# A decoder's second attention: rows kept on chip, a new spread of the row factors, and a schedule across rounds

**Trace summary.** How to read it: one execution, slowest core, us unless ns; L and a number is a source line. 1 busy time by engine, 2 the same in 40 slices (tenths; PEclk the granted TensorE clock), 3 DMA queues, 4 the chain that set the end, 5 groups by cost and what they waited for, 6 DMA issues and landing times. The chain is left out here.

```text
span 1116.2 us, 19960 instructions
## 1 busy us (share of the span) xinstructions
PE 839.5 (75%) x6703; PEld 582.6 (52%) x6703; DVE 667.9 (60%) x1608; ACT 410.2 (37%) x1154; POOL 370.5 (33%) x583
## 2 busy tenths in 40 slices
PE   7898513999999999526088698796957303899997
PEld 4698411666666666325055475664735202455554
DVE  3477696444444453065033767557666697788887
ACT  2433231233333333212077656556510111344543
POOL 0200101344444444233054534254310371244442
PEclk9999655999999999859555557658575656899999
DMA  4000361366555432316914526302110301144441
GB/s 143 6 1 1 109 209 27 89 177 164 123 127 145 100 49 50 62 40 120 201 39 78 86 41 87 78 4 42 39 38 3 104 0 57 45 126 126 127 126 52
DMA packets 104202, 90.38 MB, mean 81 GB/s; under 512 B 58006, under 2 KB 92054, under 8 KB 103862
## 3 DMA queue, kind: packets, MB, share of 16 engines
q1 hardware_dynamic: 95094, 76.57, 26.7%
q0 software_dynamic: 9024, 12.71, 6.6%
HBM read 68.99 MB, written 19.14 MB: 79 GB/s over the span
## 5 line engine op out<-in xcount | busy, mean ns | idle before, releaser
L899 PE MATMUL ps<-e_w,e_xgt 128*128 x376 | 158.7, 545 | 1.4 <-ACT e_xgt L950 1.4
L1606 ACT ACTIVATE a_e<-ps,a_nmax 128x128 f32<-128x128 f32 (+1 forms) x256 | 104.4, 422 | 92.7 <-DVE a_nmax L1655 92.7
L1655 DVE TENSOR_REDUCE a_nmax<-ps 128x2 f32<-128x256 f32 (+1 forms) x128 | 65.4, 552 | 92.7 <-PE ps L1471 92.2
L264 PE MATMUL ps<-ident,xn 128*128 128x128 f32 x96 | 22.5, 402 | 120.6 <-DVE xn L246 113.0
L1483 PE MATMUL ps<-ident,a_e 128*128 128x128 f32 x384 | 87.6, 393 | 30.1 <-ACT a_et L1622 26.6
L848 POOL DMA_INDIRECT e_total<-e_y,e_ids x47 | 75.5, 1607 | 77.0 <-DMA e_total<-e_y,e_ids 39.7
L1875 POOL TENSOR_TENSOR e_wb<-e_staged,one 128x768 bf16<-128x768 f32 x48 | 71.6, 1495 | 88.6 <-PE ps L1968 88.6
L840 POOL DMA_INDIRECT e_xg<-e_rows,e_ids x47 | 48.8, 1038 | 133.0 <-DVE e_ids L1056 125.6
L920 PE MATMUL ps<-e_w,e_ht 128*128 x376 | 89.5, 381 | 1.3 <-ACT e_ht L959 0.8
L899 PEld LDWEIGHTS ps<-e_w,e_xgt 128*128 128x128 f32 x376 | 68.5, 192 | 40.8 <-issue 38.5
L1053 DVE COPY e_id_back<-ps 128x2 f32<-128x2 f32 x47 | 7.5, 159 | 135.3 <-PE ps L878 135.3
(11 more groups left out here) (267 smaller groups left out, 1733.9 us busy)
## 6 DMA issues: line engine op xcount, KB each, us to landing
e_staged<-in_e_w SPq DMA_DIRECT2D x48, 384.0 KB, 3.0
a_lt<-a_dqk SPq DMA_DIRECT2D x72, 128.0 KB, 6.0
e_w<-in_e_gate SPq DMA_DIRECT2D x16, 384.0 KB, 3.6
e_w<-in_e_up SPq DMA_DIRECT2D x16, 384.0 KB, 4.9
e_w<-in_e_down SPq DMA_DIRECT2D x16, 384.0 KB, 5.2
a_dqk<-a_qk SPq DMA_DIRECT2D x8, 512.0 KB, 7.7
a_de<-a_dg SPq DMA_DIRECT2D x16, 128.0 KB, 3.4
a_blk<-a_de SPq DMA_DIRECT2D x4, 512.0 KB, 4.0
```

Source lines behind the costliest of these rows:

```text
L899: last = pe.matmul(k.ps[:, 2 * (b % 2) + m, 0:H0], xgt[:, b % 2, c, :], w[:, bass.ds(expert_of[b] % W0RING, 1), at:at + H0].rearrange("p a ...
L1606: last = act.activation(e[:, at % 2, i, cols], bank[:, cols], ACT.Exp, bias=nmax[:, kind, head + i, t:t + 1], accum_out=den[:, kind, b % 2 ...
L1655: dve.tensor_reduce(nmax[:, kind, head:head + 2, t], pair[:, :, cols], AX.X, ALU.max, negate=True)\
```

**Starting point.**

- time, median of three runs (lowest to highest): 1121.86 us (1118.73 to 1122.36)
- the profiled execution: its own time: 1117.96 us
- the profiled execution: its span in the profile: 1116.2 us
- mean granted TensorE clock: 0.795
- busy: TensorE products, VectorE, ScalarE, GpSimd: 839.5, 667.9, 410.2, 370.5 us
- second attention: first and last mask product of its score steps: 559.3 and 811.0 us

**Reference program.**

```python
s = jnp.einsum('bihd,bjhd->bhij', k, k) * scale          # after rope on q and k
strict = idx[:, None] > idx[None, :]
e = jnp.where(strict, jnp.exp(s - m), 0.0)
p = e / jnp.where(denom == 0, 1.0, denom)
L = p * beta.transpose(0, 2, 1)[..., None]               # beta: one factor a row and head
A = L + jnp.eye(T)[None, None]
u = jax.scipy.linalg.solve_triangular(A, v.transpose(0, 2, 1, 3), lower=True)
sc = jnp.where(causal, jnp.einsum('bihd,bjhd->bhij', q, k) * scale, -jnp.inf)
attn = jax.nn.softmax(sc, axis=-1)
o = jnp.einsum('bhij,bhjd->bihd', attn, u).reshape(B, T, HID)
return o @ Wo
```

**Change tried.** The turned q and k of all batches lie in tiles that later hold the exponentials. The slots of batches 0 to 2 are loaded from there, those of batch 3 still through DRAM. The row factors go to the layouts of the blocks and of the solve by small TensorE products with slices of the identity and one VectorE copy, in place of a ScalarE copy and transfers through DRAM and across partitions. The order becomes one of steps counted from a batch's entry (a batch enters every 16): VectorE's part of the inverse takes one piece a step from step 17, the solve steps 27 to 34, which reach over the border of a round, attention 35 to 39, and the last addition 41. The last batch's half inverse runs on VectorE instead of GpSimd. Diagonal blocks leave and return in an order of their own in the queue. Each step adds two TensorE products of zeros, 384 columns wide, onto the scores. Lines that are only moved are cut.

```diff
-        et_last = tmp("et11", [P, HN, E1COLS], F32)
-        v = et_last[:].rearrange("p h c -> p (h c)")[:, 0:TILES * HN * HD]\
-            .rearrange("p (t g i d) -> p t g i d", t=TILES, g=4, i=HN // 4)
+        et_qk = [tmp(f"et1{j}", [P, HN, E1COLS], F32) for j in range(2)]
+        third = lambda j, n: et_qk[j][:].rearrange("p h c -> p (h c)")[:, n * TILES * HN * HD:(n + 1) * TILES * HN * HD]
+        v = third(1, 0).rearrange("p (t g i d) -> p t g i d", t=TILES, g=4, i=HN // 4)
+        turned = [[half.rearrange("p (x i s) -> p x i s", x=2, i=2) for half in (region[:, 0:2 * 2 * S], region[:, 2 * 2 * S:])]
+                  for region in (third(0, 0), third(0, 1), third(1, 1), third(0, 2))]
...
         def spread_slots(sp, b):
-            sp.wait_ge(qk_out, 16 * 2 * (b + 1))
             for m in range(3):
                 for a, part in enumerate((0, 1, 0) if m == RK else (0, 0, 1)):
                     for i in range(2):
                         first = SLOT * i + HD * a
-                        sp.dma_start(lt[b % 2][first:first + HD, m, :, :].bitcast(F32), dqk[b, part, :, :, min(m, 1), i, :])\
-                          .then_inc(slots_in[b % 2], 16)
+                        rows = turned[b][part][:, min(m, 1), i, :] if b < B - 1 else dqk[part, :, :, min(m, 1), i, :]
+                        sp.dma_start(lt[b % 2][first:first + HD, m, :, :].bitcast(F32), rows).then_inc(slots_in[b % 2], 16)
...
+                    sp.wait_ge(low_out, TPB)
+                    spread_slots(sp, 0)
...
-        BEFORE = {0: STEPS[0:2], 1: STEPS[2:4], 2: STEPS[4:6], 3: STEPS[6:7], 4: STEPS[7:8], 5: STEPS[8:9]}
-        SOLVE = {7 + s: s for s in range(BLOCKS1)}
-        ATTEND = {0: range(0, 3), 1: range(3, 6), 2: range(6, 9), 3: range(9, 12), 4: range(12, 16)}
-        INVERT_DEN, TURN_DEN, OUT_DEN, WEIGH_O, PROJECT, ADD = 0, 1, 2, 5, 6, 7
+
+        FACTORS, TURN_S, S_IN = 9, 9, 10
+        HALVES = {13: range(0, 4), 14: range(4, 8), 15: range(8, 12), 16: range(12, 15)}
+        REST = {17: STEPS[0:1], 18: STEPS[1:2], 19: STEPS[2:3] + STEPS[4:5], 20: STEPS[3:4], 21: STEPS[5:6], 22: STEPS[6:7],
+                23: STEPS[7:8], 24: STEPS[8:9]}
+        SOLVE = {27 + s: s for s in range(BLOCKS1)}
+        INVERT_DEN, TURN_DEN, OUT_DEN, WEIGH_O, PROJECT, ADD = 35, 36, 37, 40, 41, 41
+        ATTEND = {35: range(0, 3), 36: range(3, 6), 37: range(6, 9), 38: range(9, 12), 39: range(12, 16)}
+        PAIRS = PAIRS1 * B
+        LAST = PAIRS1 * (B - 1) + ADD + 1
+
+        def due(step, at):
+            b, rest = divmod(step - at, PAIRS1)
+            return b if rest == 0 and 0 <= b < B else -1
+
+        def events(step, table):
+            return [(due(step, at), table[at]) for at in table if due(step, at) >= 0]
...
-                    pool.wait_ge(s_in, 16 * (b + 1))
-                    pool.tensor_tensor(blk, blk, s_blk[:].rearrange("p (r o) -> p r o", o=1).broadcast_to([P, BLOCK, BLOCK]),
+                    pool.wait_ge(s_in, b + 1)
+                    pool.tensor_tensor(blk, blk, s_of_block(b).rearrange("p (r o) -> p r o", o=1).broadcast_to([P, BLOCK, BLOCK]),
                                        ALU.mult).then_inc(scaled, 1)
+                    if b == B - 1:
+                        continue
...
+                def blocks_out(b):
+                    sp.wait_ge(diag_out, 8 * (HN // 2) * (b + 1))
+                    for q in range(P // BLOCK):
+                        sp.dma_start(de[b, q].rearrange("g i t r c -> r (g i t) c"),
+                                     dg[BLOCK * q:BLOCK * (q + 1), :, :, :, :].rearrange("r g i t c -> r (g i t) c"))\
+                          .then_inc(de_out, 16)
+
+                def blocks_in(b):
+                    sp.wait_ge(de_out, 16 * 4 * (b + 1))
+                    sp.dma_start(blk.rearrange("p r c -> p (r c)"),
+                                 de[b].rearrange("q g i t r c -> (q g i t) (r c)")).then_inc(blk_in, 16)
+
+                spread_slots(sp, 1)
+                for part in range(2):
+                    sp.dma_start(dqk[part].rearrange("d g x i s -> (d g) (x i s)"),
+                                 turned[B - 1][part].rearrange("p x i s -> p (x i s)")).then_inc(qk_out, 16)
                 for q in range(P // BLOCK):
                     for g in range(4):
                         sp.dma_start(vq[BLOCK * g:BLOCK * (g + 1), q, :, :, :], v[BLOCK * q:BLOCK * (q + 1), :, g, :, :]).then_inc(v_in, 16)
+                sp.wait_ge(qk_out, 16 * 2)
+                blocks_out(0)
+                blocks_in(0)
                 for b in range(B):
...
-                                     dg[BLOCK * q:BLOCK * (q + 1), :, :, :, :].rearrange("r g i t c -> r (g i t) c"))\
-                          .then_inc(de_out, 16)
-                    sp.wait_ge(de_out, 16 * 4 * (b + 1))
-                    if b >= 1:
-                        sp.wait_ge(inverted, b)
-                    sp.dma_start(blk.rearrange("p r c -> p (r c)"),
-                                 de[b].rearrange("g i t q r c -> (g i t q) (r c)")).then_inc(blk_in, 16)
-                    sp.wait_ge(s_out, b + 1)
-                    sp.dma_start(ds[b], s_turned[:]).then_inc(ds_out, 16)
-                    sp.wait_ge(ds_out, 16 * (b + 1))
-                    sp.dma_start(s_blk[:], ds[b].rearrange("a (q r) -> (a q) r", q=P // BLOCK)).then_inc(s_in, 16)
-                    if b >= 2:
-                        sp.wait_ge(r_product, 14 * (b - 1))
-                        sp.wait_ge(r_ready, 14 * (b - 1))
-                    for q in range(P // BLOCK):
-                        for g in range(4):
-                            sp.dma_start(share[BLOCK * g:BLOCK * (g + 1), b % 2, q, :, :],
-                                         s_by_quarter[BLOCK * q:BLOCK * (q + 1), b % 2, g, :, :])\
-                              .then_inc(share_in[b % 2], 16)
                     if b + 2 < B:
                         sp.wait_ge(scored, PAIRS1 * (b + 1))
                         spread_slots(sp, b + 2)
                     sp.wait_ge(inverted, b + 1)
-                    sp.dma_start(dy[b].rearrange("g i t q c r -> (g i t q) (c r)"),
+                    sp.dma_start(dy[b].rearrange("g i t q c r -> q (g i t) (c r)"),
                                  inv.rearrange("p c r -> p (c r)")).then_inc(dy_out, 16)
+                    if b + 1 < B:
+                        blocks_out(b + 1)
                     sp.wait_ge(dy_out, 16 * (b + 1))
                     if b >= 2:
                         sp.wait_ge(u_product, 16 * (b - 1))
                     for g in range(4):
                         sp.dma_start(xt[b % 2][BLOCK * g:BLOCK * (g + 1), :, :, :].rearrange("c i s r -> c (i s) r"),
                                      dy[b, g].rearrange("i t q c r -> c (i t q) r")).then_inc(xt_in[b % 2], 16)
+                    if b + 1 < B:
+                        blocks_in(b + 1)
...
                     for i in range(2):
                         bank = k.ps[:, 2 * (at % 2) + i, :]
+                        pe.matmul(bank[:, 0:E1COLS], identb[:], nothing[:].broadcast_to([P, E1COLS]), start=False, stop=False,
+                                  skip_group_check=True)
                         for col in (0, 2 * P):
                             last = pe.matmul(bank[:, col:col + P], identb[:], mask[kind][:], start=False, stop=True,
                                              skip_group_check=True)
...
                     if b >= 2:
                         pe.wait_ge(added, b - 1)
-                    pe.transpose(k.ps[0:HN * TPB, 7, 0:P], s_by_quarter[:, b % 2, :, :, :].rearrange("p g i t -> p (g i t)"), k.ident[:])\
-                      .then_inc(s_turn, 1)
+                    if b >= 1:
+                        pe.wait_ge(s_in, b)
+                    s = s_by_quarter[:, b % 2, :, :, :]
+                    for q in range(P // BLOCK):
+                        rows = slice(BLOCK * q, BLOCK * (q + 1))
+                        pe.matmul(k.ps[rows, 7, 0:BLOCK], s.rearrange("p g i t -> p (g i t)"), k.ident[:, rows], start=True,
+                                  stop=True, skip_group_check=True)
+                    for q in range(P // BLOCK):
+                        for g in range(4):
+                            n = HN // 4 * TPB
+                            last = pe.matmul(k.ps[BLOCK * g:BLOCK * (g + 1), 7, BLOCK + n * q:BLOCK + n * (q + 1)],
+                                             k.ident[:, BLOCK * q:BLOCK * (q + 1)], s[:, g, :, :].rearrange("p i t -> p (i t)"),
+                                             start=True, stop=True, skip_group_check=True)
+                    last.then_inc(s_turn, 1)
...
+                for step in range(LAST):
+                    rows = events(step, SOLVE)
+                    if due(step, PROJECT) >= 0:
+                        project(due(step, PROJECT))
+                    if step < PAIRS:
+                        scores(step // PAIRS1, step % PAIRS1)
+                    for b, row in rows:
```

(201 more changed lines are left out.)

1 line of the change is left out of this document (removed).

**After the run.** Run time went down by 0.83%.

The changed kernel took 1111.0 us (median of six runs, 1107.4 to 1115.7) where the kernel before took 1120.7 us: a ratio of 0.9917, interval 0.9895 to 0.9940. Faster by about 10 us, not by the 56 us of the forecast, and outside its range. The profiled execution took 1115.7 us (span 1113.9 us), the longest of the six, and the 1118.0 us of the one before lie under all of its six runs, so the two traces are 2.2 us apart where the medians are 9.7 us apart. The mean granted clock rose from 0.795 to 0.837.

What follows compares the result with a forecast made beforehand. In the second attention, TensorE at half clock was taken to set much of the score steps' pace, after a start waiting on loads. Sum: 1121.9 - 28 (start) - 32 (steps) + 4 (tail) = 1066 us, range 1030 to 1102 us.

Steps and rivals of the forecast that it cites:

- The start: Second attention before the first score product: only the first batch's 18 loads stand ahead, scores start near 530 us, 28 us saved.
- The 64 steps: Second attention's score steps: zeros hold the clock high for about half, inverse freed earlier; 3.5 us a step, 32 us saved.
- The tail: End of second attention: last batch's inverse moves to VectorE, last solve four steps back; 4 us lost.
- The strongest way to the other side: Score steps: clock stays at 0.50, zeros add 40 to 58 us, time near 1140 us; chance of slower 0.07.

**Why the prediction was wrong.**

The main cause, outright: the change rewrote one 512 KB transfer, the write of the finished inverse to DRAM, so that its outermost dimension is 4 instead of 128. The write then took 10.0 us instead of 2.65 us in the last batch, the solve of each of the four batches waits for it, and this ate about 21 of the microseconds that the rest of the change had won. With this write alone split into four of 32 rows each, the changed kernel took 1089.7 us instead of 1111.0 us; with only this slow pattern put into the kernel before, that kernel took 1151.0 us instead of 1118.1 us.

- **The start, forecast at 28 us saved: right.** TensorE's first score product came at 530.9 instead of 558.6 us, 27.7 us earlier, as only the first batch's slots had to be loaded and none of the turned rows went through DRAM first.
- **The term that was missing.** The sum had three terms, and the transfers between inverse and solve were in none. The new pattern stood in the diff, `q (g i t) (c r)`; I read it as a new order of rows and charged nothing. The write took 10.0 us with the DMA engines 0.22 busy, where the old pattern took 2.65 us with them 0.95 busy. With the write repaired, the steps that wait for a solve's first row were 6.9, 4.6 and 3.4 us shorter in the first three batches and the last batch's wait 6.7 us, together 22 us. The Trainium skill has a rule for this in "DMA: Bandwidth & Descriptors", section "Why a DMA increments its semaphore by 16 and not by 1": the number of engines is the largest up to 16 that divides the slowest dimension of both sides of the copy. By that rule this write has 4 engines of 16, and an estimate by it, four times the old write's 2.65 us, is 10.6 us; the trace agrees with its 10.0 us and its share of 0.22 instead of 0.95.
- **The 64 steps, forecast at 32 us saved, by a clock that zeros hold high in about half of them and an inverse that is free earlier: they took 3 us more.** From VectorE's first row maximum to its last it was 251.3 us before and 254.5 us after. The clock came as forecast: over these steps its mean was 0.60 before and 0.79 after, 0.61 without the zeros, so with levels of 0.50 and 1.00 it was high for an estimated 0.58 of the time. What failed is the step from the clock to the pace. TensorE was busy for 14 us less (196.6 against 210.2 us) but idle for 18 us more (58.5 against 40.8 us, the windows less their busy time), and 12 us of that idle time went when the write was repaired. With the write repaired the steps took 231.6 us, in the trace of the shortest of four runs, so the term was worth 20 us at most and the rest was over-sized; why the rest did not come is open. All in all the zeros gave 4 us: the changed kernel took 1115.2 us without them.
- **The tail, the last batch's inverse and solve behind the last maximum, forecast at 4 us lost: it lost 20.5 us.** 7.5 us lie behind the finished inverse, where the slow write is. The other 13.0 us are the inverse itself: VectorE had it finished 31.2 us after the last maximum instead of 18.2 us, as it also does the half that GpSimd did before (finished at 795.7 us, 8 us after the last maximum) and its pieces stand in order between the last solve rows of the batch before. Putting back the old places of solve and inverse, GpSimd's half of the last inverse and the old order of the queue, on top of the repaired write, brought the 31.2 us to 17.5 us and the kernel from 1089.7 to 1078.3 us.
- **The strongest way to the other side, a clock that stays at 0.50: not what happened.** The mean clock rose from 0.795 to 0.837 over the whole kernel.

The three terms of the path, start, steps and tail, add up: 27.1 us saved (by the first maximum), 3.3 and 20.5 us lost, leaves 3.3 us; the next stage's first statistics came 3.2 us earlier in the two traces. The medians differ by 9.7 us, and as the trace of the changed kernel is that of its longest run, the losses in these terms are those of that run. What stays open: which part of the 11 us from 1089.7 to 1078.3 us the steps' order, GpSimd's half and the queue give; the old step order with the new queue order was slower by 15 us with the slow write and 23 us with the repaired one, so the parts do not add. What spreading the row factors by TensorE gave by itself was not measured.

**What to carry to other kernels.**

When a diff touches the pattern of a transfer, read the size of its outermost dimension before anything else: the same bytes in a pattern of 4 by 32 rows took nearly four times as long as in 128 rows, and the repair is one loop. Price every transfer that stands between a producer and its consumer, also those that the change only rearranges. Check that the engine which you relieve is the one that the path waits for: here the clock rose as planned, and a wait for a transfer took the gain. Move a consumer's step and the order of the queue that feeds it together, for in a queue that works in order a transfer that still waits for its data holds back all behind it (here 17 to 19 us in the step of the first solve row).

**What the runs showed of the hardware.**

The slow write holds more than itself: the four issues behind it (a_de, 128 KB each) took 10.4 us to leave the queue, against 3.4 us behind four quick writes, although none of them waits for the write in the program. And products of zeros raised the mean granted clock of the score steps from 0.61 to 0.79, and between 540 and 580 us from 0.59 to 1.00. They did not hold it everywhere: in solve steps, where most products are the solve's, 16 columns wide, it was 0.50 between 700 and 720 us with TensorE busy throughout, and 0.96 between 640 and 650 us. No run shows what makes the difference.
